# A decoder layer in f32: weight splits moved between engines, and three steps of the software pipeline reordered

**Profiler page.** One profiled execution on the slowest core, in us unless ns is written; L12 is line 12 of the kernel. 1 busy time (PEld: TensorE's weight loads), 2 busy tenths in 40 slices (PEclk: granted clock), 3 DMA queues, 4 the chain that ended last, 5 costly groups with the idle time before them and its releaser, 6 DMA issues.

```text
span 409.0 us, 8977 instructions
## 1 busy us (share of the span) xinstructions
PE 383.3 (94%) x3416; PEld 342.8 (84%) x3416; DVE 304.5 (74%) x558; ACT 222.0 (54%) x400; POOL 178.1 (44%) x147
## 2 busy tenths in 40 slices
PE   8889977999999999999999999968979999999994
PEld 7779876988888899798889889857878798989894
DVE  4676796689788968978978896889746658575555
ACT  5987648646356454555634645463445346474550
POOL 1024263184465458248545535823391347140223
PEclk9999989999999999999999999989998999999998
DMA  7756110010001001011000102100000000101011
GB/s 235 223 157 223 28 51 2 27 51 2 2 26 51 0 27 51 0 26 51 0 0 26 51 0 103 52 2 2 0 2 0 2 2 6 48 0 53 1 53 51
DMA packets 9320, 17.25 MB, mean 42 GB/s; under 512 B 1360, under 2 KB 3792, under 8 KB 8912
## 3 DMA queue, kind: packets, MB, share of 16 engines
q1 hardware_dynamic: 9296, 16.92, 12.6%
HBM read 14.82 MB, written 2.10 MB: 41 GB/s over the span
## 4 chain that ended last, share of the span: by engine, by line
PE 47%; DVE 17%; issue 15%; POOL 14%; ACT 6%; POOLq 0%; DVEq 0%; ACTq 0%
PE bank L471 11%; PE bank L625 10%; PE bank L618 9%; POOL rr L1592 5%; PE bank L412 4%; PE bank L343 3%; DVE work_c L1313 3%; POOL rn L1567 2%; PE bank L549 2%; POOL x1b L1582 2%; PE bank L566 2%; DVE work_a L1261 1%; POOL rsA L1571 1%; DVE qTs L1180 1%; DVE work_b L1313 1%
## 5 line engine op out<-in xcount | busy, mean ns | idle before, releaser
L1123 ACT ACTIVATE hid<-bank,B 128x512 f32<-128x512 f32 x32 | 22.0, 688 | 33.7 <-PE bank L618 33.5
L625 PE MATMUL bank<-W2h,hidh 128*128 128x256 f32 x128 | 36.9, 288 | 0.3 <-DVE hidl L1165 0.2
L625 PE MATMUL bank<-W2l,hidh 128*128 128x256 f32 x128 | 36.4, 284 | 0.0
L625 PE MATMUL bank<-W2h,hidl 128*128 128x256 f32 x128 | 36.3, 284 | 0.0
L1313 DVE TENSOR_TENSOR work_c<-bank,Mask 128x512 f32<-128x512 f32 x48 | 30.2, 681 | 7.5 <-PE bank L549 7.5
L1165 DVE TENSOR_TENSOR hidl<-hid,hidh 128x512 fp32r<-128x512 f32 x32 | 23.5, 751 | 15.4 <-ACT hidh L1125 15.3
L885 ACT ACTIVATE x<-x1b,nmB,rsB 128x256 f32<-128x256 f32 x16 | 8.7, 593 | 36.5 <-POOL nmB L1574 36.5
L1562 POOL TENSOR_TENSOR cTl<-cT,cTh 128x512 fp32r<-128x512 f32 x8 | 10.2, 1276 | 37.7 <-ACT cTh L805 37.7
L625 PEld LDWEIGHTS bank<-W2h,hidh 128*128 128x128 f32 x128 | 24.5, 191 | 2.2 <-issue 0.9
L618 PE MATMUL bank<-x2Th,W1h 128*128 128x512 f32 x64 | 25.8, 403 | 0.0
L618 PE MATMUL bank<-x2Th,W1l 128*128 128x512 f32 x64 | 25.2, 393 | 0.0
(11 more groups left out here) (231 smaller groups left out, 1395.2 us busy)
## 6 DMA issues: line engine op xcount, KB each, us to landing
work_c<-in_x_feat SPq DMA_DIRECT2D x8, 256.0 KB, 3.0
cT<-in_c_feat SPq DMA_DIRECT2D x8, 256.0 KB, 2.9
xres<-in_x_tok SPq DMA_DIRECT2D x8, 256.0 KB, 2.6
W<-in_w SPq DMA_DIRECT2D x2, 1024.0 KB, 6.4
xTp<-in_x_feat SPq DMA_DIRECT2D x7, 256.0 KB, 2.6
out_rows<-xo SPq DMA_DIRECT2D x3, 512.0 KB, 2.7
work_b<-in_rope SPq DMA_DIRECT2D x1, 1024.0 KB, 5.8
out_rows<-xo SPq DMA_DIRECT2D x4, 128.0 KB, 1.9
```

Of the source, the lines that this page charges most:

```text
L625: last = mm(down_out(n, t), h[:, f % HR, t * P:(t + 1) * P], w, start=f == 0 and m == 0 and (t % 2 == 0 or not whole), stop=f == NF - 1 an ...
L1123: activation(hid[:, f % HR, :], bank[up_bank(n, f)][:], ACT.Gelu, bias=B1[:, f:f + 1]).then_inc(s_h, 1)
```

**Old kernel.**

- time, median of 3 (lowest to highest): 409.98 us (409.93 to 409.99)
- the profiled execution's own time: 410.76 us
- its span, first to last instruction: 409.0 us
- mean granted TensorE clock: 0.983
- TensorE matmul busy: 383.3 us (94%)
- VectorE busy: 304.5 us (74%)
- ScalarE busy: 222.0 us (54%)
- GpSimd busy: 178.1 us (44%)
- chain that ended last: PE 47%, DVE 17%, issue 15%, POOL 14%, ACT 6%

**Task.**

```python
def layer(x, ctx):
    x = layernorm(x + gsa(x))                 # 4 heads, 64 slots
    x = layernorm(x + retention(x, ctx, ctx)) # 16 heads of 16
    return layernorm(x + ffn(x))              # 256 -> 1024 -> 256, exact gelu

def gsa(x):
    q, k, v = swish(x @ Wq), swish(x @ Wk), x @ Wv
    f = log_sigmoid(x @ Wf) / 8.0
    s = 1.0 - exp(f)
    # per step: hk = hk*exp(f) + k s^T; p = softmax(q hk / 8); hv = hv*exp(f) + s v^T; o = p hv
    o = recurrence(q, k, v, s, f)
    return (rms_norm(o) * g_norm_w) @ Wo

def retention(query, key, value):
    q, k, v = xpos(query @ W_Q), xpos(key @ W_K), value @ W_V
    ret = ((q @ k.T) * decay_mask) @ v        # per head
    ret = (ret - ret.mean(-1)) / sqrt(ret.var(-1) + 1e-5)
    return (ret * silu(query @ g_w.T + g_b)) @ out_w.T + out_b

def ffn(x):
    return gelu(x @ w1 + b1) @ w2 + b2
```

**Modification.**

- The lower parts of W1 (two halves, in the second step) and of W2 (one half in the last step, one behind it) are written by VectorE and no longer by GpSimd.
- RQ and GW, which make RQG, are loaded ahead of OW with a semaphore of their own; ScalarE and VectorE split RQG ahead of the second step, and VectorE splits OW later in that step.
- In all steps VectorE splits x1T ahead of scaling the retention of row c (`b_normed`).
- In the last step TensorE makes `b_v`, `b_k` and `ffn_up(0, 1)` earlier and the attention's output projection later, in other banks; behind it `b_kxT`, `b_rgT` and VectorE's lower parts come in another order; GpSimd adds the bias to the first FFN tile's residual rows inside the last step, and two buffers change places for it.
- At the start the rounded copy of the decay weights is made by GpSimd instead of ScalarE, and the first keys' tanh has a buffer of its own.

```diff
...
     mx, Zs, ms, zz, rn = (sb(n, [P, NC * HA]) for n in ("mx", "Zs", "ms", "zz", "rn"))
-    PT = Sm
+    PT, th0 = Sm, lg
     Hv = sb("Hv", [P, D])
...
     hid, hidl, hidh = over("hid", [P, HR, TT], F32, "work_a"), over("hidl", [P, HR, TT], F32R, "work_a"), over("hidh", [P, HR, TT], F32R, "work_a", HR * TT)
-    x2b, yF, xo = over("x2b", [P, 4, D], F32, "qTs"), over("yF", [P, 4, D], F32, "fh"), over("xo", [P, 4, D], F32, "work_a", 2 * HR * TT)
+    x2b, yF, xo = over("x2b", [P, 4, D], F32, "fh"), over("yF", [P, 4, D], F32, "qTs"), over("xo", [P, 4, D], F32, "work_a", 2 * HR * TT)
     bnF, mvF, rsF = sb("bnF", [P, 4, 6]), sb("mvF", [P, 4, 2]), sb("rsF", [P, 4])
...
     s_w_forget, s_w_v, s_w_q, s_w_k, s_w_a, s_w_d = sem("w_forget"), sem("w_v"), sem("w_q"), sem("w_k"), sem("w_a"), sem("w_d")
-    s_w_o, s_w_kv, s_w_b, s_w_up, s_w_down = sem("w_o"), sem("w_kv"), sem("w_b"), sem("w_up"), sem("w_down")
+    s_w_o, s_w_kv, s_w_b, s_w_rqg, s_w_up, s_w_down = sem("w_o"), sem("w_kv"), sem("w_b"), sem("w_rqg"), sem("w_up"), sem("w_down")
     s_xT = [sem("xT_even"), sem("xT_odd")]
...
             load_xT(4)
-            for w, src in ((OW, ow), (RQ, rq), (GW, gw)):
-                sp.dma_start(w[:], src).then_inc(s_w_b, 16)
+            for w, src in ((RQ, rq), (GW, gw)):
+                sp.dma_start(w[:], src).then_inc(s_w_rqg, 16)
+            sp.dma_start(OW[:], ow).then_inc(s_w_b, 16)
             for n in range(5, 7):
...
 
-            def a_project(i):
+            def a_project(i, b=5):
                 pe.wait_ge(s_onT, i + 1)
...
                 pe.wait_ge(s_k, rows(i + 2))
-                project(bank[5], onT, Wo2, s_Yp)
+                if b == 7:
+                    pe.wait_ge(s_retT, i)
+                project(bank[b], onT, Wo2, s_Yp)
 
 
-            def b_k(i):
+            def b_k(i, b=7):
                 pe.wait_ge(s_cTl, i + 1)
                 pe.wait_ge(s_pwl, 4)
-                after(pe, s_retT, i)
+                if b == 7:
+                    after(pe, s_retT, i)
+                else:
+                    pe.wait_ge(s_Sb, NR * i)
                 if isinstance(i, int) and i == 0:
...
                     pe.wait_ge(s_az, B - 1)
-                project(bank[7], cT2, RKV2, s_bkp)
+                project(bank[b], cT2, RKV2, s_bkp)
 
-            def b_v(i):
+            def b_v(i, b=6):
                 pe.wait_ge(s_q, rows(i + 2))
-                if isinstance(i, int) and i == B - 1:
-                    pe.wait_ge(s_Sb, NR * i)
-                project(bank[6], cT2, RKV2, s_bvp, 1)
+                if b == 0:
+                    pe.wait_ge(s_cTl, i + 1)
+                    pe.wait_ge(s_Hv, i + 1)
+                    pe.wait_ge(s_yB, i - 1)
+                project(bank[b], cT2, RKV2, s_bvp, 1)
 
...
                 if b == 6:
-                    pe.wait_ge(s_vb, i + 1)
+                    pe.wait_ge(s_Sb, NR * i)
                 transposes(bank[b], kx, s_kx, i + 1, s_kxTp)
...
                 if n == 0 and f == 0:
-                    pe.wait_ge(s_wl, 3)
-                    pe.wait_ge(s_Hv, B)
-                    pe.wait_ge(s_yB, B - 2)
+                    pe.wait_ge(s_wl, KK)
+                    pe.wait_ge(s_vb, B)
                 if n == 0 and f == 1:
...
                 pe.wait_ge(s_hl, NF * n + f + 1)
+                if n == 0 and f % 4 == 0:
+                    pe.wait_ge(s_wl, KK + 1 + f // 4)
                 if n == 0 and f == 0:
...
                     p_v(p)
+                if late:
+                    b_v(a, 0)
                 if b is not None:
...
                 if late:
-                    b_v(a)
+                    b_k(a, 5)
                 if p is not None:
...
                 if late:
-                    b_k(a)
-                if a is not None:
-                    a_onT(a)
-                if p is not None:
-                    a_decay(p)
-                if late:
                     ffn_up(0, 0)
-                elif a is not None:
+                a_onT(a)
+                if late:
+                    ffn_up(0, 1)
+                    a_project(a, 7)
+                else:
+                    a_decay(p)
                     b_k(a)
-                a_project(a)
+                    a_project(a)
 
...
             i = B - 1
-            ffn_up(0, 1)
-            ffn_up(0, 2)
             b_kxT(i, 6)
+            ffn_up(0, 2)
             ffn_down(0, 0)
...
             b_gate(i)
-            b_rgT(i - 1)
             b_state(i)
             ffn_down(0, 1)
+            b_rgT(i - 1)
             b_qxT(i, 5)
...
 
-            def b_v(i):
+            def b_v(i, b=6):
                 act.wait_ge(s_bvp, i + 1)
                 after(act, s_ret, NR * i)
-                activation(vb[:], bank[6][:, 0:D], ACT.Copy)
+                activation(vb[:], bank[b][:, 0:D], ACT.Copy)
                 pairs = Vp.rearrange("p c (n two) e -> p c n (two e)", two=2)
-                values = bank[6].rearrange("p (c n two e) -> p c n two e", c=NC, two=2, e=EB)
+                values = bank[b].rearrange("p (c n two e) -> p c n two e", c=NC, two=2, e=EB)
                 for par in range(2):
...
             def split_weights2():
-                act.wait_ge(s_w_b, 8 * 16)
                 act.wait_ge(s_ws, 2)
-                split_upper(RQG2[0][:], RQG[:], s_pwh)
                 split_upper(OW2[0][:], OW[:], s_pwh)
...
                     split_up_weights()
+                if late:
+                    split_down_weights(0)
                 if b is not None:
...
                 if late:
-                    split_down_weights(0)
+                    split_down_weights(1)
                 if a is not None:
                     a_exp(a)
-                if late:
-                    split_down_weights(1)
                 if c is not None:
...
                 if late:
-                    b_v(a)
+                    b_v(a, 0)
                 if b is not None:
...
             f_split(0)
-            act.wait_ge(s_w_d, 16)
-            activation(DecayWr[:], DecayW[:], ACT.Copy).then_inc(s_dw, 1)
             p_tanh(0, 6, s_qp, s_thq, s_k, 0)
             p_v(0)
-            p_tanh(0, 5, s_kp, s_thk, s_q, 1)
+            act.wait_ge(s_kp, 1)
+            activation(th0[:], bank[5][:], ACT.Tanh, scale=0.5).then_inc(s_thk, 1)
             a_gates(0)
...
             split_c(0)
+            act.wait_ge(s_w_rqg, 2 * 16)
+            split_upper(RQG2[0][:], RQG[:], s_pwh)
             a_square(0)
...
 
-            def p_swish(i, b, ready, dst, done):
+            def p_swish(i, b, ready, dst, done, th=th):
                 dve.wait_ge(ready, i + 1)
...
 
-            def a_residual(i):
+            def a_residual(i, b=5):
                 dve.wait_ge(s_Yp, i + 1)
                 dve.wait_ge(s_xres, 16 * (i + 1))
-                v.tensor_tensor(yA.ap().rearrange("p c d -> p (c d)"), xres.ap().rearrange("p c d -> p (c d)"), bank[5][:],
+                v.tensor_tensor(yA.ap().rearrange("p c d -> p (c d)"), xres.ap().rearrange("p c d -> p (c d)"), bank[b][:],
                                 ALU.add).then_inc(s_yA, 1)
...
             def scale_weights2():
-                dve.wait_ge(s_w_b, 8 * 16)
+                dve.wait_ge(s_w_b, 6 * 16)
                 v.tensor_scalar(OW[:], OW[:], 0.5 * EB ** 0.5, None, ALU.mult).then_inc(s_ws, 1)
...
 
-            def split_weights2():
-                for n, (w2, w) in enumerate(((RQG2, RQG), (OW2, OW))):
-                    split_lower(w2[1][:], w[:], w2[0][:], s_pwh, n + 6, s_pwl)
+            def split_weights2(n):
+                w2, w = ((RQG2, RQG), (OW2, OW))[n]
+                split_lower(w2[1][:], w[:], w2[0][:], s_pwh, n + 6, s_pwl)
+
+            def split_up_weights(k):
+                split_lower(W1l[:, k, :], W1[:, k, :], W1h[:, k, :], s_wh, 1, s_wl)
+
+            def split_down_weights(n):
+                split_lower(W2l[:, 4 * n:4 * n + 4, :], W2[:, 4 * n:4 * n + 4, :], W2h[n][:], s_wh, n + 2, s_wl)
 
...
                     a_mask(a)
-                if second:
-                    split_weights2()
                 if b is not None:
                     rope_k(b)
-                if c is not None:
-                    b_normed(c, 4)
                 if b is not None:
                     split_bank(x1T, 5, s_x1Th, b, s_x1T)
+                if c is not None:
+                    b_normed(c, 4)
                 if a is not None:
...
                     b_gate(b)
+                if late:
+                    split_down_weights(0)
                 if c is not None:
...
                     a_sum(a)
+                if second:
+                    split_weights2(1)
+                    split_up_weights(0)
                 if b is not None:
...
                     a_norm(a)
+                if second:
+                    split_up_weights(1)
                 if late:
...
                     p_swish(p, 5, s_thk, kTs, s_k)
+                if late:
```

(76 more changed lines are left out.)

**Estimate beforehand.** TensorE was taken to bound the kernel. Waits of 8.4 us and clock of 3.6 us made 12.0 us, less 1.5 us for later masks: 10.5 us won, 399.5 us predicted, between 394.5 and 405.0.

**After the run.** The kernel now needs 2.6% less time.

The changed kernel takes 399.60 us (median; 398.78 to 399.76) against 409.99 us: ratio 0.9743, 95% interval 0.9726 to 0.9760.

What follows compares the result with a forecast made beforehand.

Steps and rivals of the forecast that it cites:

- Waits, forecast -8.4 us: TensorE's stand-stills in the second and last steps: 2.5 (keys), 4.0 (issue) and 1.9 us (gated retention) all go, 8.4 us.
- Clock, forecast -3.6 us: Second and last steps, granted clock 0.95: 1.8 us each, 3.6 us together, if an engine no longer standing still keeps its clock.
- The splits on VectorE, forecast +1.5 us: Four half splits taken over by VectorE, each at most 2.29 us: 1.5 us charged for masks that come later.
- The failed step: the loop: Repeated steps between the second and last: they change only in one VectorE swap, priced at nothing to 1 us in all.
- the forecast number: Whole kernel: 399.5 us, between 394.5 and 405.0; chance of faster 0.92, same 0.03, slower 0.05.

**Why the prediction was right, and where one step of it failed.**

**The main cause.** The kernel became 10.4 us faster chiefly because VectorE no longer waits for GpSimd. In the old last step a softmax subtraction and the sum of the roped queries, 128x512 f32 with both inputs in SBUF, took 2.9 us each beside GpSimd's splits of W2; without them they take 0.69. The first of the two in the kernel before:

```profile
263.76 2.40 POOL L1630 TENSOR_TENSOR W2l<-W,W2h 128x1024 fp32r<-128x1024 f32 x1 [0.54 <-ACT W2h L805]
...
263.80 2.91 DVE L1247 TENSOR_TENSOR work_a<-work_a,mx 128x512 f32<-128x512 f32 x1
```

VectorE splitting W2 in the kernel before, with nothing else changed, made 404.3 us of 410.2. Put back on GpSimd in the changed kernel, the splits of W2 cost 3.9 us and the split of W1 3.3 us (2.3 us of it in the second step, where W1 is split). The Trainium skill, page "SBUF — State Buffer", section "Who interferes with whom", says that a VectorE instruction with two SBUF inputs contends with a GpSimd instruction that reads SBUF, calls the shared ports an exclusive lock, and says that the order of issue decides who blocks. The trace agrees: with W1 back on GpSimd the split ended at 54.60 + 4.54 = 59.14 us and the VectorE product beside it at 55.78 + 3.91 = 59.69, 0.55 us later, although it needs only 0.68 alone. One pair in the traces did not follow the rule, GpSimd's `pow` on a small tile (last section).

**Waits, forecast -8.4 us, found -8.2.** The forecast took off three waits of TensorE: 2.5 us for the second step's keys, because RQG and OW are no longer split ahead of them; 4.0 us in and behind the last step that the profile puts down to issue (it shows nothing that TensorE waited for), because W2's split leaves GpSimd; and 1.9 us for the gated retention, because its transposes go behind other work. TensorE's idle time fell by 2.88 us in the second step and by 5.30 in the last one and its sequel. In the last step and its sequel the two causes can be told apart. First the kernel before with only W2's split moved to VectorE, then the changed kernel with only that split back on GpSimd (total us, times, longest):

```profile
PE bank L412 <- POOL rnm L1604: 1.9, 1, 1.9
PE bank L412 <- issue: 0.2, 1, 0.2
```

```profile
PE bank L413 <- issue: 2.7, 1, 2.7
PE bank L413 <- POOL rnm L1616: 0.2, 1, 0.2
```

The split took the waits put down to issue with it and left the gated retention's; the new order took the latter, as forecast. The terms are not one to one: a new wait of 1.6 us at the first down projection came in, while others that the forecast left alone went (1.5 us for a mask). In the second step the forecast's reason was not the whole one. With the splits of RQG and OW put back in front of the keys the 2.5 us wait returned and the kernel took 402.7 us; but with them moved and only W1's split back on GpSimd, the keys' wait was gone and another of 3.09 us, at the transposes of the softmax, stood in the same step. TensorE gains the whole only when W1 leaves GpSimd too, which the forecast did not say.

**Clock, forecast -3.6 us, found -5.0.** The step was right in direction, its size taken low: the forecast expected TensorE to keep its clock where it no longer stands still, and read the granted clock only up to 290 us, and the interleaved stretch behind the last step, 290 to 334 us, had 0.96 of its own. TensorE's busy time for the same matmuls fell by 1.52 us in the second step and 3.50 in the last and its sequel. With the wait for the keys put back, the granted clock of the second step fell to 0.91 in the profiled execution. But a wait does not always cost clock: with W1's split back on GpSimd TensorE stood still for 3.09 us in that step and the granted clock stayed at 1.00. What decides between the two was not tried.

**The splits on VectorE, forecast +1.5 us.** They were charged for masks that come later. The halves of W2 cost VectorE 1.2 us each, not the 2.29 us that bounded them, and no wait of TensorE for a mask is left in the last step, where there was one of 1.5 us. The new wait of 1.6 us for VectorE at the first down projection stands there with W2 split on GpSimd as well, so the splits do not make it. The charge was not needed. The 2.29 us, which VectorE took for RQG from 49.55 us on, were themselves a stretch beside GpSimd, and so were the 1.75 us for OW behind it; in the kernel before:

```profile
49.49 1.26 POOL L1604 TENSOR_TENSOR f_all<-f_all,e_all 128x512 f32<-128x512 f32 x1
50.72 2.25 POOL L1562 TENSOR_TENSOR xTpl<-xTp,xTph 128x512 fp32r<-128x512 f32 x1
...
51.76 1.75 DVE L1165 TENSOR_TENSOR OWl<-OW,OWh 128x512 fp32r<-128x512 f32 x1
```

In their new places the two splits take 1.22 and 0.69 us, so by this estimate some 2 us of the delay of the keys, for which TensorE waited 2.5 us, came from GpSimd too.

**The failed step: the loop.** The forecast priced VectorE's swap in the repeated steps, x1T split ahead of the scaled retention, at nothing to 1 us in all and left it out of its sum. It cost 3.3 us: five steps went from 171.5 to 174.8 us, and with the swap undone in the loop alone they took 171.3 and the kernel 396.3 us. What the swap could win was TensorE's wait of 0.2 us for x1T in each step (0.9 us in the five). The forecast priced nothing of what hangs on the scaled retention: GpSimd multiplies it by its gate and then runs `f_kept`, a 128x512 subtraction for the forget gates of another row, and `f_kept` moves back with it, onto VectorE's subtraction of the row maximum. In one step of the kernel before (first two rows) and of the changed one (last two), `f_kept` and that subtraction:

```profile
160.03 1.29 POOL L1604 TENSOR_TENSOR f_all<-f_all,e_all  x1
...
160.66 1.22 DVE L1247 TENSOR_TENSOR work_a<-work_a,mx 128x512 f32<-128x512 f32 x1
```

```profile
156.55 1.28 POOL L1627 TENSOR_TENSOR f_all<-f_all,e_all  x1
...
156.57 1.81 DVE L1255 TENSOR_TENSOR work_a<-work_a,mx 128x512 f32<-128x512 f32 x1
```

Before, the subtraction came when `f_kept` was half over; after, both start together, and the subtraction ends some 0.55 us after `f_kept` in either case. The 0.6 us more reach TensorE as a wait at the transposes of the decayed softmax, in each of the five steps (3.2 us in the loop); over the changed kernel's whole span (total us, times, longest):

```profile
PE bank L413 <- issue: 3.4, 6, 0.6
```

Nor was the wait for x1T won: it went, and a wait of 0.2 us for the gated retention, which now comes later, took its place in each step (1.1 us in the five).

That the whole came out at the forecast number is partly luck: the clock's and the start's extra gains (1.4 and 1.1 us) and the unneeded charge about made up for the loop's 3.3 us. The 1.1 us of the start were not forecast; in the runs with the changed start it ended between 43.8 and 45.2 us, so its size is not settled, and which part of the change made it was not tried.

**The order of TensorE's work**, with the smaller moves beside it that were not tried apart, was worth 2.5 us in the last step and its sequel once W2 was off GpSimd (73.05 us with the old order, 70.58 with the new one), and 4.6 us while it was still there. In the second step the parts need each other: 37.1 us before, 37.7 without the early split of RQG and the late one of OW, 35.1 without the move of W1, 32.7 with both. Each is one execution, and the 37.7 us come with a granted clock of 0.91 in the step.

**What to carry to other kernels.**

Before giving GpSimd a long elementwise operation, look for VectorE operations with two SBUF inputs that will run beside it: beside the GpSimd operations of 128x512 and more here, such a pair ran one after the other, and the trace shows the loser as busy, so the wait turns up as an over-long instruction and, on the engine behind, as "issue". Price a swap in a loop by everything that hangs on the operation that comes later, on every engine, and not only by the wait that the swap removes: here the swap was to remove a wait of 0.2 us, and each step became 0.65 us longer.

**What the runs showed of the hardware.**

The stretch hits neither every VectorE operation nor beside every GpSimd one. VectorE operations with an input in PSUM (the masks and the rope products, 0.68 us) kept their time beside GpSimd's work: with W1's split back on GpSimd, two rope products took 0.68 us each at 54.58 and 55.18 us, while that split ran from 54.60 to 59.14 us. And GpSimd's `pow` on 128x16, which reads both inputs from SBUF, took 2.90 us and held nobody up; from the changed kernel's loop:

```profile
150.89 2.90 POOL L1615 TENSOR_TENSOR rr<-rr,Half 128x16 f32<-128x16 f32 x1
...
152.09 0.69 DVE L1302 TENSOR_TENSOR work_c<-work_c 128x512 f32<-128x512 f32 x1
```

The same sum that took 2.86 us beside a split took 0.69 us in the midst of this `pow`, so the length of GpSimd's instruction alone does not tell what it blocks. The blocking seems to work the other way as well: in the loop GpSimd's split of x begins while VectorE's subtraction of the row maximum is still running (until 156.57 + 1.81 = 158.38 us in the step shown above) and takes 1.74 us:

```profile
157.79 1.74 POOL L1585 TENSOR_TENSOR xTpl<-xTp,xTph 128x512 fp32r<-128x512 f32 x1
```

GpSimd's split of the context, of the same shape, takes 1.27 to 1.29 us in all its eight executions. No run was made to test this direction.
